# Row maxima subtracted as three bfloat16 parts, and the weights' work on VectorE spread over two steps

## What was changed

The maxima are split on VectorE into three parts whose upper 16 bits are used as bfloat16 (three more small reduces and one more copy of the minimum per tile). They are turned as bfloat16, copied, and subtracted with bfloat16 matmuls of the same 128 columns, in which the picking matrix holds -1, -1 and +1 for the three parts. TensorE's order puts the two masks ahead of the turning of the maxima, and the turning of the hidden state between that and the subtraction. On VectorE the statistics of the next x go ahead of the maxima; the weights' powers and magic number move to the middle of the step, clamp and scale to its end, the scale one step later than the clamp. The weights' powers are taken from the upper halves only and kept in bfloat16; the buffer of the magic number is there twice; the turns of the weights are spread over two steps. The hidden state is turned one step later from three buffers instead of two.

```diff
-TURN_H = 16
+TURN_H = 17
...
 W_CLAMP = 8
-W_TURN0 = 8
-W_TURN1 = 9
-W_TURN2 = 9
+W_SCALE = 9
+W_TURN0 = 10
+W_TURN1 = 10
+W_TURN2 = 11
 HALVES = 3
+PLACES = 20
 SPARE = 6
...
-        picks = sb("picks", [P, GROUPS, P], F32)
+        places = sb("places", [P, PLACES], F32)
+        pick = sb("pick", [P, 2, GROUPS], F32)
+        picks = sb("picks", [P, GROUPS, P], BF16)
...
+        wM = (wM_even, hT[:, TILES - 2 * KINDS:TILES - KINDS, :])
         wq = wM
-
-        wpowers = hT[:, TILES - SPARE:, :].rearrange("p t c -> p (t c)").bitcast(F32)
+        wpowers = hT[:, TILES - KINDS:, :].rearrange("p t c -> p (t c)")
 
         s_ps = ps("s_ps", [P, HG, GROUPS, P], F32)
...
                 pe.wait_ge(k_copied, min(n + 2, TILES))
-                nc.tensor.transpose(turn[:, 0:P], nmax[:, n % 2, :, :].rearrange("p r c -> p (r c)"),
-                                    ident[:, :]).then_inc(n_turned, 1)
+                upper = nmax[:, n % 2, :, :].rearrange("p r c -> p (r c)").bitcast(BF16)
+                nc.tensor.transpose(turn[:, 0:P // 2].bitcast(BF16),
+                                    upper.rearrange("p (c t) -> p c t", t=2)[:, :, 1],
+                                    identb[:, :]).then_inc(n_turned, 1)
 
             def mask_turned(n):
...
+                wait(pe, th_free, hiddens_until(step if kind == 1 else step - 1))
                 for k in range(NK):
                     mm = nc.tensor.transpose(turnw[:, k * P:(k + 1) * P],
-                                             wq[:, kind, k * P:(k + 1) * P], identb[:, :])
+                                             wq[i % 2][:, kind, k * P:(k + 1) * P], identb[:, :])
...
                     mm = nc.tensor.transpose(turnh[:, k * P:(k + 1) * P],
-                                             hq[:, n % 2, k * P:(k + 1) * P], identb[:, :])
+                                             hq[:, n % 3, k * P:(k + 1) * P], identb[:, :])
                 mm.then_inc(th_ready, 1)
 
-            steps([(SCORE, scores), at(W_TURN1, turn_weights, 1), (TURN_Q, turn_q), at(WEIGH, weigh, 0),
-                   at(W_TURN2, turn_weights, 2), (TURN_K, turn_k), (SCORE, turned_scores),
-                   (SCORE, turn_maxima), (SCORE, mask_turned), (SCORE, subtract_maxima),
-                   at(WEIGH, weigh, 1), at(W_TURN0, turn_weights, 0), (TURN_H, turn_hidden)])
+            steps([(SCORE, scores), at(W_TURN2, turn_weights, 2), (TURN_Q, turn_q), at(WEIGH, weigh, 0),
+                   at(W_TURN0, turn_weights, 0), (TURN_K, turn_k), (SCORE, turned_scores),
+                   (SCORE, mask_turned), (SCORE, turn_maxima), (TURN_H, turn_hidden),
+                   (SCORE, subtract_maxima), at(WEIGH, weigh, 1), at(W_TURN1, turn_weights, 1)])
...
                                  ).then_inc(identb_ready, 1)
-            act.wait_ge(pick_ready, 1)
-            nc.scalar.activation(picks[:, :, :], pick[:, :].unsqueeze(2).to_broadcast([P, GROUPS, P]),
+            act.wait_ge(pick_ready, 3)
+            nc.scalar.activation(picks[:, :, :], pick[:, 1, :].unsqueeze(2).to_broadcast([P, GROUPS, P]),
                                  ACT.Copy).then_inc(picks_ready, 1)
...
                     act.wait_ge(wM_steps, TILES // 2 * 2)
+                    act.wait_ge(tw_ready, TILES // 2 * KINDS)
                 nc.scalar.activation(hT[:, n, :], turnh, ACT.Copy).then_inc(th_free, 1)
...
-            steps([(HIDDEN, hidden), at(W_TURN1, copy_weights, 1), (TURN_Q, copy_q),
-                   (NORMALISE, normalise), at(W_TURN2, copy_weights, 2), (TURN_K, copy_k),
-                   (WIDEN_H, widen), (COPY_VALS, copy_values), (TURN_K, scale_mask), (SCORE, copy_maxima), (SCORE, exponentials),
-                   at(W_TURN0, copy_weights, 0), (TURN_H, copy_hidden)])
+            steps([(COPY_VALS, copy_values), (HIDDEN, hidden), at(W_TURN2, copy_weights, 2),
+                   (TURN_Q, copy_q), (NORMALISE, normalise), at(W_TURN0, copy_weights, 0),
+                   (TURN_K, copy_k), (TURN_K, scale_mask), (WIDEN_H, widen), (SCORE, copy_maxima),
+                   (TURN_H, copy_hidden), (SCORE, exponentials), at(W_TURN1, copy_weights, 1)])
...
         @block.vector
         def _(dve):
+            nc.vector.memset(amax[:, :, :], 0.0).then_inc(edge_ready, 1)
             dve.wait_ge(ident_in, 16)
-            nc.vector.tensor_reduce(pick[:, :],
-                                    ident[:, :].rearrange("p (r c) -> p c r", c=HD)[:, 0:GROUPS, :],
+            nc.vector.tensor_reduce(places[:, :],
+                                    ident[:, :].rearrange("p (r c) -> p c r", c=HD)[:, 0:PLACES, :],
                                     AX, ALU.add).then_inc(pick_ready, 1)
+            dve.wait_ge(pick_ready, 1)
+            place = places[:, :].rearrange("p (s g) -> p s g", g=GROUPS)
+            nc.vector.tensor_tensor(pick[:, 0, :], place[:, 4, :], place[:, 1, :], ALU.subtract
+                                    ).then_inc(pick_ready, 1)
+            dve.wait_ge(pick_ready, 2)
+            nc.vector.tensor_tensor(pick[:, 1, :], pick[:, 0, :], place[:, 3, :], ALU.subtract
+                                    ).then_inc(pick_ready, 1)
 
             def statistics(n):
                 dve.wait_ge(x_in[n % AHEAD], (n // AHEAD + 1) * 16)
...
                 dve.wait_ge(max_ready, n * 2 + 2)
                 nc.vector.tensor_reduce(nmax[:, u, :, 0:GROUPS], tops[:, u, :, :, :], AX, ALU.min
+                                        ).then_inc(split_steps, 1)
+                nc.vector.tensor_reduce(upper_half(u, 1), tops[:, u, :, :, :], AX, ALU.min, negate=True
+                                        ).then_inc(split_steps, 1)
+
+            def upper_half(u, s):
+
+                half = nmax[:, u, :, s * GROUPS:(s + 1) * GROUPS].bitcast(BF16)
+                return half.rearrange("p r (g t) -> p r g t", t=2)[:, :, :, 1]
+
+            def pairs(u, s):
+
+                both = nmax[:, u, :, s * GROUPS:(s + 2) * GROUPS]
+                return both.rearrange("p r (t g) -> p r g t", t=2)
+
+            def split_maxima(n):
+                u = n % 2
+                dve.wait_ge(split_steps, n * 4 + 2)
+                nc.vector.tensor_reduce(nmax[:, u, :, 2 * GROUPS:3 * GROUPS], pairs(u, 0), AX, ALU.add
+                                        ).then_inc(split_steps, 1)
+                dve.wait_ge(split_steps, n * 4 + 3)
+                rest = nmax[:, u, :, 2 * GROUPS:3 * GROUPS].unsqueeze(3)
+                nc.vector.tensor_reduce(upper_half(u, 3), rest, AX, ALU.min, negate=True
+                                        ).then_inc(split_steps, 1)
+                dve.wait_ge(split_steps, n * 4 + 4)
+                nc.vector.tensor_reduce(nmax[:, u, :, 4 * GROUPS:5 * GROUPS], pairs(u, 2), AX, ALU.add
                                         ).then_inc(nmax_ready, 1)
 
...
+                wait(dve, th_ready, n - 2)
+                nc.vector.tensor_tensor(blocks_last(hq[:, n % 3, :]), blocks_last(zb[:, n % 2, :]),
+                                        fac_of[:, n % 4, :].unsqueeze(1).to_broadcast([P, BLOCK, NB]),
                                         ALU.mult).then_inc(hq_ready, 1)
 
...
                 wait(dve, wM_steps, i * 2)
-                nc.vector.tensor_scalar(wpowers.bitcast(I32),
-                                        wy[:, :, :].rearrange("p k d -> p (k d)").bitcast(I32),
-                                        EXP_FIELD, None, ALU.bitwise_and).then_inc(wM_steps, 1)
+                halves = wy[:, :, :].rearrange("p k d -> p (k d)").bitcast(U16)
+                nc.vector.tensor_scalar(wpowers.bitcast(U16),
+                                        halves.rearrange("p (d t) -> p d t", t=2)[:, :, 1],
+                                        EXP_FIELD >> 16, None, ALU.bitwise_and).then_inc(wM_steps, 1)
 
             def weight_magic(n):
                 if n % 2:
                     return
                 i = n // 2
                 dve.wait_ge(wM_steps, i * 2 + 1)
-                wait(dve, tw_ready, i * KINDS)
-                nc.vector.tensor_scalar(wM[:, :, :].rearrange("p k d -> p (k d)"), wpowers, W_MIN_POW,
+                wait(dve, tw_ready, (i - 1) * KINDS)
+                nc.vector.tensor_scalar(wM[i % 2][:, :, :].rearrange("p k d -> p (k d)"), wpowers, W_MIN_POW,
                                         W_MAGIC, ALU.max, ALU.mult).then_inc(wM_steps, 1)
 
...
-            steps([(OUT, reciprocals), (OUT, weigh_outputs), 
-                   (SHIFT2, shifts2), (SCORE, maxima), (SCORE, limit_maxima),
-                   (W_MAXIMA, weight_maxima), (W_FACTORS, weight_factors), (W_CLAMP, clamp_weights), (W_CLAMP, scale_weights),
-                   (OUT, statistics2), (STATS, statistics), (OUT, mean_and_variance2),
-                   (STATS, mean_and_variance), (HIDDEN, hidden_maxima), (SCALE_H, clamp_hidden),
-                   (HIDDEN, hidden_powers), (SCALE_H, scale_hidden), (HIDDEN, hidden_factors),
```

(67 more changed lines are left out.)

## The program it belongs to

```python
x = x + xattn(layernorm(x), ctx, ctx)      # 16 heads of 32, causal softmax, 32 sequences of 128 x 512
h = layernorm(x)
gate, up = q_act(h) @ q_w(w_gate).T, q_act(h) @ q_w(w_up).T       # 512 -> 2048
x = x + q_act(silu(gate) * up) @ q_w(w_down).T                    # 2048 -> 512

# q: blocks of 32 along the last axis share a power of two taken from the block's largest magnitude;
# each element is then rounded to a few mantissa bits and clipped (activations 3 bits, weights 1 bit)
```

## Baseline

| | |
|---|---|
| median of 3 runs (lowest to highest) | 771.28 us (769.02 to 772.07) |
| profiled execution | 771.65 us, span 769.9 us |
| PE busy over the span | 709.2 us (92%) |
| DVE busy | 614.4 us (80%) |
| ACT busy | 533.4 us (69%) |
| POOL busy | 440.9 us (57%) |

### One profiled run, no edit

One profiled execution on the slowest core, in us unless ns is written; L12 is line 12 of the kernel. 1 busy time (PEld: TensorE's weight loads), 2 busy tenths in 40 slices (PEclk: granted clock), 3 DMA queues, 4 the chain that ended last, 5 costly groups with the idle time before them and its releaser, 6 DMA issues. The chain is left out here.

```text
span 769.9 us, 22773 instructions
## 1 busy us (share of the span) xinstructions
PE 709.2 (92%) x8759; PEld 488.1 (63%) x8800; DVE 614.4 (80%) x1425; ACT 533.4 (69%) x887; POOL 440.9 (57%) x451
## 2 busy tenths in 40 slices
PE   3999998999999999899749999999999999999996
PEld 3889887888888788788624444444444444444442
DVE  4568988688988889798558888888888888888886
ACT  4446465666767667675577778777778777777775
POOL 4666798677797777778634444444444444444442
PEclk9989998799999999998659999999999999999999
DMA  5332223232223232211000000000000000000001
GB/s 181 98 99 76 77 73 97 73 98 73 72 81 97 72 99 71 68 44 32 2 1 0 29 15 29 29 28 15 28 29 14 29 28 28 15 29 29 15 28 42
DMA packets 20988, 39.28 MB, mean 51 GB/s; under 512 B 2320, under 2 KB 2448, under 8 KB 20880
## 3 DMA queue, kind: packets, MB, share of 16 engines
q1 hardware_dynamic: 20880, 37.82, 15.0%
HBM read 29.43 MB, written 8.39 MB: 49 GB/s over the span
## 5 line engine op out<-in xcount | busy, mean ns | idle before, releaser
L974 POOL TENSOR_TENSOR fz<-inter,finv 128x512 fp8e4<-128x512 f32 x128 | 151.1, 1181 | 215.2 <-DVE finv L1023 215.2
L956 ACT ACTIVATE fzb<-fz 128x512 bf16<-128x512 fp8e4 x128 | 144.0, 1125 | 0.0
L988 DVE TENSOR_TENSOR inter<-sg,u_ps 128x512 f32<-128x512 f32 x128 | 87.9, 687 | 56.5 <-ACT sg L943 50.2
L912 PE MATMUL g_ps<-gateT,hT 128*128 128x512 bf16 x497 | 130.0, 381 | 2.3 <-PEq L165 1.3
L912 PE MATMUL u_ps<-upT,hT 128*128 128x512 bf16 x499 | 130.4, 381 | 0.7
L963 ACT ACTIVATE iT<-t_ps 128x512 bf16<-128x512 bf16 x128 | 76.4, 597 | 78.4 <-PE t_ps L920 78.4
L930 PE MATMUL y_ps<-downT,iT 128*128 128x512 bf16 x499 | 129.6, 379 | 0.7
L429 PE MATMUL o_ps<-vals,pT 128*128 128x33 f32 x1024 | 127.7, 281 | 2.3 <-issue 2.3
L429 PEld LDWEIGHTS o_ps<-vals,pT 128*128 128x128 f32 x1024 | 124.1, 198 | 6.8 <-issue 3.1
L660 POOL TENSOR_TENSOR wy<-wM,wy 128x512 f32<-128x512 bf16 x48 | 54.5, 1162 | 68.0 <-DVE wM L823 68.0
L516 ACT ACTIVATE pT<-s_ps 128x1024 f32<-128x1024 f32 x64 | 62.0, 1021 | 43.7 <-PE s_ps L416 43.7
(11 more groups left out here) (89 smaller groups left out, 1195.5 us busy)
## 6 DMA issues: line engine op xcount, KB each, us to landing
x<-x_dram SPq DMA_DIRECT2D x32, 256.0 KB, 2.7
ctx<-ctx_dram SPq DMA_DIRECT2D x32, 256.0 KB, 2.9
out_dram<-y SPq DMA_DIRECT2D x32, 256.0 KB, 2.0
wraw<-w_gate_dram SPq DMA_DIRECT2D x16, 256.0 KB, 3.4
wraw<-w_up_dram SPq DMA_DIRECT2D x16, 256.0 KB, 3.8
wraw<-w_down_dram SPq DMA_DIRECT2D x16, 256.0 KB, 4.5
ident<-identity_dram SPq DMA_DIRECT2D x1, 64.0 KB, 1.8
```

Source lines behind the costliest of these rows:

```text
L912: mm = nc.tensor.matmul(to[:, s, :], hT[:, tile, k * P:(k + 1) * P], w[:, k, cols], start=(k == 0), stop=(k == NK - 1))
L956: nc.scalar.activation(blocks_last(zb[:, s, :]), z8[:, c % 3, :].rearrange("p (b j) -> p j b", b=NB), ACT.Copy).then_inc(zb_ready, 1)
L974: nc.gpsimd.tensor_tensor(z8[:, c % 3, :].rearrange("p (b j) -> p b j", b=NB), inter[:, s, :].rearrange("p (b j) -> p b j", b=NB), inv[:, ...
L988: nc.vector.tensor_tensor(inter[:, s, :], sg[:, s, :], u_ps[:, s, :], ALU.mult).then_inc(inter_ready, 1)
```

## Expected

VectorE was taken to become the bound of the attention phase, with feed-forward unchanged. Winning 0.7 us a tile over 15 tiles and 0.25 us over 17, about 10.5 + 4 = 14.5 us, gave 757 us, range 742 to 769 us.

## Measured

Slower: a run takes 1.8% more time than it did.

The kernel became slower: 786.73 us median (783.17 to 788.99) against 771.59 us of the kernel before in the same comparison, ratio 1.0185, 95% interval 1.0139 to 1.0232. The profiled execution took 788.91 us with a span of 787.1 us. Of the 17.2 us of span, 15.8 us lie ahead of the feed-forward phase, whose first matmul starts at 415.62 us instead of 399.83 us.

A forecast was written before the change was run, and what follows sets the result against it.

The forecast's parts named there:

- TensorE would save 24.5 us with the shorter subtraction: Attention phase, TensorE: the subtraction falls from 38.2 us in float32 to 13.7 us in bfloat16, 0.77 us a tile.
- The 7.1 us of waiting for the copied maxima would mostly go: Attention phase, TensorE: the turned hidden state fills this gap; with the shorter subtraction TensorE alone gives back about 31 us.
- The split would cost VectorE 0.84 us a tile: Attention phase, VectorE: four more small instructions a tile, dependent ones 0.24 us apart, add 0.84 us a tile.
- the 27 us by which VectorE's work was said to grow: Attention phase, VectorE: the split's 0.84 us a tile, taken over the whole phase, adds 27 us.
- VectorE would become the bound, at about 10.4 us a tile late in the phase: Attention phase: VectorE needs about 10.4 of 10.7 us a tile late, 9.95 of 11.2 early, running almost without gaps.
- 14.5 us would be won: Attention phase, whole gain: about 10.5 us over the first 15 tiles plus 4 us over the other 17.
- about 10.5 were counted: Attention phase, first 15 tiles: 0.7 us a tile won, about 10.5 us.
- about 4 were to be won: Attention phase, the other 17 tiles: 0.25 us a tile won, about 4 us.
- The strongest way to the other side, powers read with a stride from 16-bit halves being slower: VectorE, attention: slower powers and the split's chain add 1.0 us a tile beyond the sum, about 780 us; slower given 0.08.

## Afterwards

### Why the prediction was wrong

The main cause of the slower time is the bfloat16 subtraction itself (bfloat16 matmuls in place of float32 ones, with the split on VectorE that they need), and not the order of VectorE's work: with VectorE's old order put back and the bfloat16 subtraction kept, the kernel was still 1.0% slower than the one before (776.4 us). With the float32 subtraction put back alone, and everything else as changed, the kernel took 765.5 us (ratio to the kernel before 0.9951, 0.992 to 0.9982) instead of 786.7 us (1.0185, 1.0139 to 1.0232). Done alone in the kernel before it cost 3.3%. In steps, each with its ratio: the rest of the change (the orders, the second buffer, the spread turns, the powers in bfloat16) brings 0.5%; the shorter TensorE work on top of it, with only one part of the maximum subtracted, loses 1.3% (to 1.0084); VectorE's three instructions of the split lose another 1.0% (to 1.0185). In the old orders of the kernel before, the same two steps lost 1.2% (to 1.012) and another 2.1% (to 1.033).

- *TensorE would save 24.5 us with the shorter subtraction.* As busy time of that group this was right: 38.2 us became 13.3 us. As time it was wrong, and this is the step that failed: it counted a busy engine's saving as time wherever VectorE left room for it, as if what remains would follow at the same speed and without new waits. With 25 us less for TensorE in the kernel before, and one 0.18 us instruction a tile more for VectorE, the time rose by 1.2%. TensorE came earlier to results that were not ready: its wait for the scaled weights from 60 to 345 us grew from 3.0 to 16.5 us, while VectorE waited 7.9 instead of 2.9 us for GpSimd to finish them, and the granted clock there fell from 0.94 to 0.87. In the changed kernel it waits for the attention output instead (19.8 us against 1.4 us in that stretch), and the clock is 0.85. Behind such a wait the same 32 matmuls took 2.03 us, elsewhere 1.11 us, the levels of 1.2 and 2.4 GHz. The Trainium skill, "TensorE: Matmul & The Clock Gate", Part 1, says that the throttled state is the default and that activity releases it; the trace agrees in part. Of the thirteen stretches at the lower level from 60 to 345 us in the changed kernel, nine begin shortly behind a wait of 1 us or more. The other four, 27.3 of 85.3 us, do not: the clock is 0.50 from 168.87 to 179.11 us, and from 155 us until then TensorE had no wait over 0.31 us. So at most a part of the time at the lower level stands behind such waits, and what lowers the clock elsewhere is not shown. What the clock costs is an estimate from the clock: 0.85 against 0.94 in 285 us is 2 x 0.09 x 285 = 51 us more at half speed, up to 26 us of work at full speed, about what the subtraction saved. The runs of the kernel before show that price too: those with a clock of 0.962 or more over the whole execution took 764 to 767 us, those at 0.945 to 0.949 took 771 to 775 us.

- *The 7.1 us of waiting for the copied maxima would mostly go.* They did not: 6.9 us remain, 4.1 of them for the copy. Turning the hidden state in the gap does not cover it, and the masks, which used to lie there, now go ahead.

- *The split would cost VectorE 0.84 us a tile.* Its instructions follow each other at 0.10 to 0.22 us, from 245.99 to 246.84 us: 0.85 us for all five, 0.74 us more than the one before. The size was right. Its effect was about 1.0%, 8 us (1.0185 to 1.0084 of 770 us), and in the old orders 2.1%, 16 us; both are less than the 27 us by which VectorE's work was said to grow.

- *VectorE would become the bound, at about 10.4 us a tile late in the phase.* It was busy 97% of the time from 240 to 300 us, but a tile took about 11.5 us: from the attention output of tile 15 to that of tile 31 (the start of its reciprocals on VectorE) it took 391.29 - 206.55 = 184.7 us, and before the change 379.87 - 203.89 = 176.0 us, 11.0 us a tile. A term was missing from that sum: the clamp and the scale of the hidden state grew from 0.33 and 0.43 to 1.00 and 1.21 us, 1.45 us a tile, since they now run while GpSimd works. Yet this is not the main cause. The kernel with the float32 subtraction back has them at 0.99 and 1.21 us and took 765.5 us; and when they were moved to where they took 0.47 and 0.69 us, the changed kernel stayed at 787.3 us.

- *14.5 us would be won.* By tiles: the first attention output came 4.0 us later (37.70 against 33.70 us), tiles 0 to 15 won 1.3 us where about 10.5 were counted, tiles 15 to 31 lost 8.8 us where about 4 were to be won, and from the last attention output to the feed-forward phase it took 4.4 us longer (24.3 against 20.0 us). The last part belongs to the rest of the change: it is 24.7 us with float32 back too. Together 15.8 us lost up to the feed-forward phase.

- *The strongest way to the other side, powers read with a stride from 16-bit halves being slower,* did not occur: they took 0.96 us against 0.95 us before.

What stays open: how the 1.3% for the shorter TensorE work divides between the waits and the clock, and whether the waits are what lowers the clock. Sixteen more transposes in every second step brought the changed kernel to 777.5 us (ratio 1.0038 to 1.0189), but this interval overlaps that of the changed kernel without them. In the changed kernel with the hidden state's clamp and scale moved ahead they changed neither time nor clock, though TensorE then waited only 12.6 us from 60 to 345 us, less than the 18.9 us of the kernel before: the clock was 0.84 there, and 0.94 in the kernel before. That bfloat16 matmuls in the place of float32 ones lower the clock by themselves is a rival that no run separates. Filling with matmuls that are no transposes was not tried.

### What to carry to other kernels

A busy share of 95% on TensorE doesn't make each microsecond taken from it a microsecond won: look for what it will wait for once it is faster, and read the granted clock as a part of the price, since part of the remaining work may run at half speed. Where a second engine is near 90% busy, run the shorter TensorE work alone, with nothing added to the other engine, before paying VectorE for it. A reordering that merely moves instructions can lengthen them: compare their mean duration by group before and after, and then test whether that length reaches the end.

### What was not expected of the hardware

Less work for TensorE made the kernel slower twice: 775.1 against 768.7 us in the old order (ratio 1.012, 1.005 to 1.0189), and a ratio of 1.0084 against 0.9951 in the new one. And the granted clock was 0.84 in a kernel in which TensorE waited less than in the kernel before, where it was 0.94.

VectorE's bfloat16 clamp and scale of 128x512 took 0.28 and 0.42 us with GpSimd idle (at 395 us) and 0.87 to 1.28 us while it worked, from 121 to 380 us in the trace of the changed kernel. There each of the 23 clamps ends 0.15 us and each of the 23 scales 0.24 to 0.29 us after an instruction of GpSimd ends: at 250 us, for one, they end at 251.53 and 252.72 us, and two of GpSimd's at 251.38 and 252.47 us. The Trainium skill, "SBUF — State Buffer", "SBUF: two separate sides", says that VectorE and GpSimd share one pair of ports as an exclusive lock, held for a whole instruction, for some of VectorE's forms; these durations agree with it. The weights' maxima, a reduce, took 1.74 us in both kernels.
